# Scores and maxima as 64-row matmuls on two partition halves

**Profiler page.** One profiled execution on the slowest core, in us unless ns is written; L12 is line 12 of the kernel. 1 busy time (PEld: TensorE's weight loads), 2 busy tenths in 40 slices (PEclk: granted clock), 3 DMA queues, 4 the chain that ended last, 5 costly groups with the idle time before them and its releaser, 6 DMA issues.

```text
span 1015.0 us, 10759 instructions; the slowest of 8 cores (1010.6 to 1015.0 us)
## 1 busy us (share of the span) xinstructions
PE 953.5 (94%) x3796; PEld 452.5 (45%) x3796; DVE 779.8 (77%) x1247; ACT 496.0 (49%) x616; POOL 537.8 (53%) x312
## 2 busy tenths in 40 slices
PE   5898999999999999989989989999999999999997
PEld 2443465544344344334654436654343443343264
DVE  8688367779888988966667865587889988988563
ACT  6466412445545455454646662234545555455533
POOL 7523200788787787863211230028788787787410
PEclk8799999899999999999989999999999999999999
DMA  4000100000000000000000000000000000000001
GB/s 97 1 0 1 43 1 1 1 0 1 1 1 1 1 1 1 1 0 1 13 19 11 1 1 1 1 0 1 1 1 1 1 1 1 1 0 1 1 11 31
DMA packets 3045, 6.27 MB, mean 6 GB/s; under 512 B 1072, under 2 KB 1264, under 8 KB 2928
## 3 DMA queue, kind: packets, MB, share of 16 engines
q1 hardware_dynamic: 2768, 5.55, 2.4%
q10 hardware_dynamic: 224, 0.04, 0.0%
HBM read 3.49 MB, written 2.10 MB: 6 GB/s over the span
## 4 chain that ended last, share of the span: by engine, by line
PE 67%; DVE 24%; issue 5%; ACT 2%; POOL 1%; DMA 0%; ACTq 0%; DVEq 0%; POOLq 0%
PE acc L497 28%; PE work L497 24%; PE ring L497 15%; DVE mx L1229 9%; DVE mx L1290 3%; DVE octs L1261 2%; DVE pc L1348 2%; DVE wnum L1281 1%; DVE mx_cols L1241 1%; DVE inv L1341 1%; DVE mx_cols L1244 1%; DVE inv L1308 1%; PE acc L775 1%; DVE pooled L1268 1%; DVE y_pad L1356 1%
## 5 line engine op out<-in xcount | busy, mean ns | idle before, releaser
L1002 ACT ACTIVATE probs<-work 128x1024 f32<-128x1024 f32 x320 | 318.3, 1024 | 295.4 <-PE work L497 273.8
L462 POOL TENSOR_TENSOR duos<-probs 128x1024 f32<-128x1024 f32 x120 | 296.4, 2470 | 205.2 <-ACT probs L1002 195.2
L1229 DVE TENSOR_REDUCE mx<-ring 128x1 f32<-128x512 f32 x414 | 277.6, 686 | 51.3 <-PE ring L497 47.1
L497 PE MATMUL acc<-probs,pt_ct 128*64 128x512 f32 x1024 | 262.1, 612 | 0.8 <-DVE wnum L1281 0.8
L497 PE MATMUL ring<-keys,qs 128*128 128x512 f32 x530 | 227.5, 453 | 19.6 <-DVE keys L1502 7.1
L497 PE MATMUL work<-qs,keys 128*128 128x512 f32 x640 | 206.5, 410 | 1.3 <-ACT probs L1002 1.3
L469 POOL TENSOR_TENSOR quads<-duos 128x512 f32<-128x512 f32 x120 | 156.9, 1308 | 52.6 <-DVE octs L1261 40.7
L497 PEld LDWEIGHTS ring<-keys,qs 128*128 128x128 f32 x530 | 99.6, 193 | 186.4 <-DVE mx L1229 103.3
L497 PEld LDWEIGHTS work<-qs,keys 128*128 128x128 f32 x640 | 120.3, 194 | 56.0 <-issue 26.6
L497 PEld LDWEIGHTS acc<-probs,pt_ct 128*64 128x64 f32 x1024 | 56.8, 136 | 100.8 <-issue 82.1
L1290 DVE TENSOR_REDUCE mx<-ring 128x1 f32<-128x512 f32 x116 | 76.1, 686 | 18.9 <-PE ring L497 18.1
(11 more groups left out here) (136 smaller groups left out, 843.1 us busy)
## 6 DMA issues: line engine op xcount, KB each, us to landing
out<-octs SPq DMA_DIRECT2D x16, 128.0 KB, 2.3
x_in<-in_x SPq DMA_DIRECT2D x4, 256.0 KB, 4.9
x_in<-in_x SPq DMA_DIRECT2D x1, 1024.0 KB, 8.2
pc<-in_w_c SPq DMA_DIRECT2D x1, 576.0 KB, 5.3
pc<-in_w_c2p SPq DMA_DIRECT2D x1, 288.0 KB, 5.9
pc<-in_w_c2c SPq DMA_DIRECT2D x1, 288.0 KB, 6.6
idn<-in_ident SPq DMA_DIRECT2D x1, 64.0 KB, 5.4
wi<-in_w_in ACTq DMA_DIRECT2D x1, 32.0 KB, 3.8
```

The source lines that it names most:

```text
L462: nc.gpsimd.tensor_tensor(duos[:, :, :], probs[:, slot:slot + 2, :], probs[:, slot + 2:slot + 4, :], ALU.add).then_inc(duo_ready, 1)
L497: return nc.tensor.matmul(o, a, r, start=start, stop=stop)
L1002: nc.scalar.activation(probs[:, s % 8:s % 8 + 2, :], work[:, s % 4:s % 4 + 2, :], ACT.Exp).then_inc(exp_done, 1)
L1229: v.tensor_reduce(mx[:, par, lt, kc:kc + 1], ring[:, bank, :] if isinstance(bank, int) else bank, AX.X, ALU.max).then_inc(max_done, 1)
```

**Old kernel.**

- median of 3 runs: 1015.83 us (1015.74 to 1015.93)
- profiled execution, span of the slowest core: 1015.0 us
- spans of the 8 cores: 1010.6 to 1015.0 us
- TensorE busy: 953.5 us, 94%
- VectorE busy: 779.8 us, 77%
- GpSimd busy: 537.8 us, 53%
- ScalarE busy: 496.0 us, 49%
- chain of waits: TensorE / VectorE: 67% / 24%

**Task.**

```python
# layer 0: 4096 queries, 1024 keys (max-pooled), 8 rows deep
beta = softmax(einsum('bcs,bct->bst', theta, phi), axis=-1)
o = einsum('bct,bst->bcs', g, beta)
x = gamma * einsum('oc,bchw->bohw', w_o, o) + x
# layer 1: p = relu(bn(conv3x3(x))), then 4096 queries, 4096 keys, 8 rows deep
energy = einsum('nlo,nom->nlm', q, k)
attn = softmax(energy, axis=-1)
p = gamma_pa * einsum('ncm,nlm->ncl', v, attn) + p
# a branch with channel attention beside it, two more 3x3 convolutions, the sum, a 1x1 output
```

**Patch.** The keys are kept in two halves of the partitions: `keys` is half as wide, with key tiles of one kind in rows 0 to 33 and of the other in rows 64 to 97. The queries of both layers are written to `qall` rows 0 to 63, and a DMA copies rows 0 to 33 to rows 64 to 97. A score or maximum matmul takes 34 rows of one half, and a pair of scores takes one half each, beginning with the half that the last maximum did not use. `row` writes the maxima into `qall` in place, once for each half; `qs` and `stage` are gone. The first 24 of the 32 first maxima of layer 1 in each image, which lie between convolution taps, use all 128 rows with a copy of the queries padded by zeros (`q_pad`).

```diff
-UNIT_TAPS = (9, 12, 15)
+UNIT_TAPS = (11, 13, 16)
-ACT_STEP0 = "t e0 e1 h e2 r e3 y"
+ACT_STEP0 = "e0 e1 h e2 r e3 y"
...
+HALF = 64
+ROWS_K = 34
+QK_ROWS = 96
...
-        keys = sb("keys", [P, L], F32R)
-        qall = sb("qall", [P, L])
-        qs = sb("qs", [P, 3, CHUNK], F32R)
+        keys = sb("keys", [P, L // 2], F32R)
+        qall = sb("qall", [P, L], F32R)
+        q_pad = sb("q_pad", [P, 2, CHUNK], F32R)
...
+        def key_tile(layer, q, h):
+            return 4 * h + q if layer == 0 else 8 * (q // QT) + QT * h + q % QT
+        def half_rows(h):
+            return slice(HALF * h, HALF * h + ROWS_K)
...
+            def copy_queries(b, layer, c):
...
+                q = qall[half_rows(0), chunk(c)].bitcast(F32)
+                sp.dma_start(qall[half_rows(1), chunk(c)].bitcast(F32), q).then_inc(q_twice[n % 2], 16)
+                if layer == 1 and c == 0:
+                    for h in range(2):
+                        sp.dma_start(q_pad[half_rows(h), h, :].bitcast(F32), q).then_inc(q_padded, 16)
...
-            fills += [(qall[32:C, :], 0.0), (keys[C:P, 0:KEYS[0]].bitcast(F32), 1.0)]
+            fills += [(keys[C:P, 0:CHUNK].bitcast(F32), 1.0)]
...
+            half_given = [1]
+            def halves():
+                return (0, 1) if half_given[0] else (1, 0)
+            def tile_max(c, lt, kc, bank):
+                h, cols = kc % 2, chunk(kc // 2)
+                half_given[0] = h
+                mm(bank, qall[half_rows(h), bass.ds(c * CHUNK + lt * P, P)],
+                   keys[half_rows(h), cols]).then_inc(smax_ready, 1)
...
             def score_pair(b, layer, c, par, q):
                 pe.wait_ge(exp_done, pair_no(b, layer, c, q + 1))
-                for t in (2 * q, 2 * q + 1):
-                    last = mm(work[:, t % 4, :], keys[:, t * P:(t + 1) * P], qs[:, par if layer else c % 3, :])
+                for h in halves():
+                    last = mm(work[:, (2 * q + h) % 4, :], keys[half_rows(h), q * P:(q + 1) * P],
+                              qall[half_rows(h), chunk(c)])
                 last.then_inc(scores_ready, 1)
...
-                nc.scalar.copy(qs[32:34, c % 2 if layer else c % 3, :],
-                               ring[MX_COL:MX_COL + 2, bank, :]).then_inc(row_in, 1)
+                for h in range(2):
+                    last = nc.scalar.copy(qall[HALF * h + 32:HALF * h + ROWS_K, chunk(c)],
+                                          ring[MX_COL:MX_COL + 2, bank, :])
+                last.then_inc(row_in, 1)
...
-            def stage(b, layer, c):
-                nc.scalar.copy(qs[0:C, c % 2 if layer else c % 3, :], qall[0:C, chunk(c)]).then_inc(staged, 1)
```

More of the change, by code:

```diff
@@ L113 @@
             "w14")
-ACT_STEP1 = "t r e0 k e1 e2 e3 e4 e5 e6 e7 e8 e9 e10 e11 y e12 e13 e14 e15"
+ACT_STEP1 = "r e0 k e1 e2 e3 e4 e5 e6 e7 e8 e9 e10 e11 y e12 e13 e14 e15"
 DVE_STEP1 = "u u u u k u u a3 u u u u u n0 u u u n1 n2 u n3 u n4 u u u u n5 u u u a0 u u y u u u a1 u u u u f a2"
@@ L173, in build @@
         proj_p = sb("proj_p", [P, C])
-        wqk = sb("wqk", [P, C])
+        wqk = sb("wqk", [P, P])
         w1 = sb("w1", [P, 2, TAPS, P], F32R)
@@ L179, in build @@
         bn = sb("bn", [P, 2, 6])
-        bqk_m = sb("bqk_m", [C, 1])
+        bqk_m = sb("bqk_m", [QK_ROWS, 1])
         bv_g = sb("bv_g", [C, 1])
@@ L190, in build @@
         ones = sb("ones", [P, 32])
-        keys = sb("keys", [P, L], F32R)
-        qall = sb("qall", [P, L])
-        half_a, half_b = qall[C:P, 0:CHUNK], qall[C:P, CHUNK:2 * CHUNK]
-        qs = sb("qs", [P, 3, CHUNK], F32R)
+        keys = sb("keys", [P, L // 2], F32R)
+        qall = sb("qall", [P, L], F32R)
+        q_pad = sb("q_pad", [P, 2, CHUNK], F32R)
         pooled = sb("pooled", [P, KEYS[0]])
@@ L201, in build @@
         quads = sb("quads", [P, 4, CHUNK])
+        half_a, half_b = quads[0:C, 0, :], quads[0:C, 1, :]
         octs = sb("octs", [P, 4, CHUNK])
@@ L212, in build @@
         inv = sb("inv", [P, CHUNK])
-        theta = (wnum[0:32, :], inv[0:32, :])
+        theta = sb("theta", [C, 2, CHUNK])
         mx = sb("mx", [P, 2, QT, 8])
@@ L249, in build @@
         gt_copied = sem("gt_copied")
-        staged = sem("staged")
+        pads_zeroed = sem("pads_zeroed")
+        q_twice = [sem(f"q_twice{i}") for i in range(2)]
+        q_padded = sem("q_padded")
         smax_ready = sem("smax_ready")
@@ L324, in mix_no, with copy_no @@
             return b * (NCH + 1) + c
+        def copy_no(b, layer, c):
+            return (2 * b + layer) * NCH + c
+        def key_tile(layer, q, h):
+            return 4 * h + q if layer == 0 else 8 * (q // QT) + QT * h + q % QT
+        def half_rows(h):
+            return slice(HALF * h, HALF * h + ROWS_K)
         def chunk(c):
@@ L370, in _ @@
                     .then_inc(x_part_in[i], 16)
+            def copy_queries(b, layer, c):
+                n = copy_no(b, layer, c)
+                if n == 0:
+                    sp.wait_ge(pads_zeroed, 1)
+                if layer == 0:
+                    sp.wait_ge(theta_split, b * NCH + c + 1)
+                else:
+                    sp.wait_ge(queries_split, b * NCH + c + 1)
+                if n >= 2:
+                    sp.wait_ge(q_twice[n % 2], n // 2 * 16)
+                q = qall[half_rows(0), chunk(c)].bitcast(F32)
[3 more added lines that the diff above has]
+                        sp.dma_start(q_pad[half_rows(h), h, :].bitcast(F32), q).then_inc(q_padded, 16)
             loads = ((idn[:], ident), (proj_y[0:C, :], ident[0:C, 0:C]), (proj_y[C:96, :], w_o0),
@@ L386, in store @@
                         .then_inc(out_stored[k % 2], 16)
+            for c in range(NCH):
+                copy_queries(0, 0, c)
             for b in range(B):
@@ L392, in _ @@
                     sp.dma_start(x_in[0:C, :], x[b + 1]).then_inc(x_loaded, 16)
-                for k in range(NCH // 2):
-                    store(b, k)
+                for c in range(NCH):
+                    copy_queries(b, 1, c)
+                for c in range(NCH):
+                    if c % 2 == 1 and c >= 3:
+                        store(b, (c - 3) // 2)
+                    if b + 1 < B:
+                        copy_queries(b + 1, 0, c)
+                store(b, NCH // 2 - 1)
             for s in out_stored:
@@ L403, in _ @@
             fills = [(x_in[C:P, i * L // X_PARTS:(i + 1) * L // X_PARTS], 0.0) for i in range(1, X_PARTS)]
-            fills += [(qall[32:C, :], 0.0), (keys[C:P, 0:KEYS[0]].bitcast(F32), 1.0)]
-            later = [(keys[32:C, KEYS[0]:L].bitcast(F32), 1.0), (keys[C:P, KEYS[0]:L].bitcast(F32), 1.0)]
+            fills += [(keys[C:P, 0:CHUNK].bitcast(F32), 1.0)]
+            later = [(keys[32:C, CHUNK:L // 2].bitcast(F32), 1.0), (keys[C:P, CHUNK:L // 2].bitcast(F32), 1.0)]
             for pad in (y_pad, c_pad):
@@ L424, in split_theta @@
                 pool.wait_ge(theta_copied, b * NCH + c + 1)
-                nc.gpsimd.tensor_tensor(qall[0:32, chunk(c)].bitcast(F32R), theta[c % 2], coarse[0:32, c % 2, :],
+                nc.gpsimd.tensor_tensor(qall[0:C, chunk(c)], theta[:, c % 2, :], coarse[0:C, c % 2, :],
                                         ALU.subtract).then_inc(theta_split, 1)
@@ L501, in _, with copied, max_unit @@
             pe.sem_inc(ones_done, 1)
[L503 to L511, removed]
+            half_given = [1]
+            def halves():
+                return (0, 1) if half_given[0] else (1, 0)
+            def copied(b, layer, c):
+                n = copy_no(b, layer, c)
+                pe.wait_ge(q_twice[n % 2], (n // 2 + 1) * 16)
+            def tile_max(c, lt, kc, bank):
[3 more added lines that the diff above has]
+                   keys[half_rows(h), cols]).then_inc(smax_ready, 1)
+            def max_unit(c, u, bank):
+                n = TILES[1] // QT
+                tile_max(c, u // n, u % n, bank)
             def bank0_free(b, had):
@@ L537, in unit0 @@
                 if n % TILES[0] == 0:
-                    pe.wait_ge(staged, step_no(b, 0, c) + 1)
+                    copied(b, 0, c)
                 if n in (0, QT):
@@ L544, in unit0 @@
                 bank0_free(b, had)
-                mm(bank0(bank, step), qs[:, c % 3, lt * P:(lt + 1) * P],
-                   keys[:, kc * CHUNK:(kc + 1) * CHUNK]).then_inc(smax_ready, 1)
+                tile_max(c, lt, kc, bank0(bank, step))
             def max_row(b, layer, c, par, bank):
                 pe.wait_ge(mx_ready, step_no(b, layer, c) + 1)
+                if c == 0:
+                    copied(b, layer, 0)
                 for lt in range(QT):
@@ L599, in weigh_pair @@
                     pe.wait_ge(num_taken, b * NCH + (c + 1))
-                for t in (2 * q, 2 * q + 1):
-                    h = C * (t % 2)
+                for h in range(2):
+                    t = key_tile(layer, q, h)
                     w, bank = (gt[:, t, :], par) if layer == 0 else (pt_ct[:, t, 0:C], 0)
```

(64 more changed lines are left out.)

**After the run.** Slower: a run takes 6.2% more time than it did.

| | before | after |
|---|---|---|
| median | 1015.88 us | 1076.76 us |
| ratio of the times, 95% interval | | 1.062 (1.057 to 1.067) |
| profiled execution, span of the slowest core | 1015.0 us | 1083.5 us |
| mean granted clock, by core | 0.977 to 0.983 | 0.863 to 0.901 |
| TensorE busy | 953.5 us, 94% | 980.6 us, 91% |

A forecast was written before the change was run, and what follows sets the result against it. TensorE set the pace before; afterwards VectorE would bound layer 1's steps. Gains of 35 us in 14 steps with maxima, 6 in layer 0 and 2 in the last steps and start gave 1015.8 - 43 = 973 us, range 953 to 1002.

The forecast's parts named there:

- two row halves run at once: Score and maximum matmuls: neighbours on opposite row halves overlap, as column halves starting 0.01 us apart already do.
- some 26 of the 64 slots of a step: Layer 1 step, 32 scores and 32 maxima at 0.23 us: 26 vanish, about 6 us, TensorE falls to about 30.5.
- the forecast's slower case: Row halves don't overlap; array switches (0.05 us per group) and doubled copy add 1 to 1.5 us a step; 1035 us; slower 0.10.
- VectorE would be busy 95% of a step: Layer 1 steps with maxima: VectorE's 33.4 us makes a step 35.1 us, 2.5 less, in 14 steps: 35 us.
- In layer 0, a gain of 6 us: Sixteen short steps, VectorE busy 33.20 and TensorE 36.08 of 40 us, leave less room: 6 us.
- the second copy of the row of maxima on ScalarE: Second row copy on ScalarE is short and stays hidden, adding no time.
- the copies of the queries by DMA stay hidden: Copies by DMA start a step ahead and stay hidden, adding no time.

The follow-up runs named there:

- the 64-row kernel: The changed kernel with each half matmul, and the copies of the queries, on 64 rows instead of 34, halves still overlapping; 1018.80 us, 1.002 times the kernel before.

**Why the prediction was wrong.**

The main cause: matmuls on 34 rows, where the kernel used 128, make the chip grant TensorE half its clock for about a quarter of the span (an estimated 297 us on the slowest core, from its mean clock of 0.863; 47 us before). The change cut the mean granted clock from 0.98 to 0.89 (median of a die), and the time went from 1015.9 to 1076.8 us. Cutting the rows of the old kernel to 34, with nothing else changed and nothing overlapping, gave a clock near 0.81 and 1196.5 us; cutting them to 64 gave 0.94 and 1054.8 us. Giving the changed kernel 64 rows in each half, of which 30 add nothing to the result, brought the clock to 0.95 and the time to 1018.8 us. Of the 104 us between the forecast of 973 us and the measured time, 58 came back that way. The other 46 are a gain from the overlap that was forecast too large, new waits, and a clock still below that of the kernel before; no run prices each of them alone.

- That two row halves run at once, as two column halves already did, was right. Scores and maxima on opposite halves start within 0.01 us. With 34 rows the whole change, overlap included, makes 1196.5 into 1076.8 us; with 64 rows, 1054.8 into 1018.8 us. The Trainium skill, TensorEngine Tiling (Array Packing), section Key Properties, says that tiles operate independently; the common start agrees.
- That the clock would stay as it was is the step that failed, and it was not even written down: every duration in the sum was one at full clock. The changed kernel's first step of layer 1 took 46.5 us at a mean clock of 0.57, against 36.4 before, and in the middle of it TensorE was busy 10.00 of 10 us at half clock. It wasn't that fewer rows make a matmul slower: where the clock was full, a step took 37.3 us on 64 rows without overlap and 37.4 on 128.
- That some 26 of the 64 slots of a step (the times of one score or maximum matmul each) would vanish, 6 us of TensorE's time a step, was too much. With 64 rows and full clock TensorE's busy time fell from 36.23 to 32.88 us, 3.4 us. The timeline shows how little a group gives: three maxima and two score pairs took 1.70 us to the next weighing pair instead of 1.82, though two of the maxima started together with a score. A maximum alone before a weighing pair took 0.42 us where it took 0.32, 0.1 us that the change from row halves back to all rows seems to cost (not tested by itself), twice what the forecast's slower case allowed (0.05 us, a figure that no row of the kernel before showed).
- That VectorE would be busy 95% of a step, so that it takes 35.1 us, was another wrong term. At full clock the step took 36.7 us, VectorE busy 32.6 of them (89%), a gain of 0.7 us instead of 2.5. VectorE's work isn't spread evenly in a step: in the first third the chain of waits runs mostly through TensorE, in the rest mostly through VectorE, so that its share of the whole step stayed below the forecast. With VectorE's reductions cut to half of their columns (0.42 us each instead of 0.68) in both kernels, the gain of the overlap rose to 1.7 us a step (34.6 against 36.3).
- In layer 0, a gain of 6 us was expected. With 64 rows a steady step there took 9.8 us at full clock where it took 9.4 before. That the second copy of the row of maxima on ScalarE (0.58 us each) stays hidden was wrong: TensorE waited for these copies 9.4 us in all in the 64-row kernel and 6.7 us in the changed one, against 1.3 us before. They are not the whole reason, since with the shortened reductions TensorE waited as long for them (9.7 us) and a step of layer 0 took 8.5 us with the overlap and 8.6 without. A kernel with one copy alone wasn't tried.
- That the copies of the queries by DMA stay hidden was wrong by a little: TensorE stood 2.5 us for the first of them and 2.2 us for the two padded ones, after 5.81, 5.55 and 4.79 us on the chain of waits.
- The strongest way to the slower side was put as row halves that don't overlap, with a time of 1035 us. The halves overlap, and the time is beyond that. The right rival would have been the clock, whose mean of 0.977 on the slowest core put some 47 us at half even in the kernel before.

The Trainium skill, TensorE: Matmul & The Clock Gate, Part 1, says that the clock is gated by how busy TensorE has recently been. By that rule a TensorE without pauses keeps or soon regains its full clock, and the old kernel with its rows cut to 34 would have stayed near 1016 us. This case's traces differ: with TensorE busy 51.0 of 51.1 us a step on 34 rows the mean clock was 0.67, and with 36.2 of 37.4 us on 128 rows it was 1.00. The measurement decides: in this kernel the busy share in the profile doesn't tell the clock.

That VectorE's pace and TensorE's waits for it bring the clock down was tested and isn't the main cause: reductions over half of the columns in the changed kernel left the clock at 0.86 to 0.89. The time fell to 1050.0 us, 27 us less, but the same edit took 32 us off the old kernel, whose clock was 0.98.

**What to carry to other kernels.**

Rows that meet zeros in the other operand cost no time of their own here (37.3 us a step on 64 rows, 37.4 on 128) and kept the clock up (0.98 on 128, 0.94 on 64, 0.81 on 34), so before a matmul is cut to fewer rows, ask what the granted clock will do and try the cut alone. When two halves are to overlap, try them filled with rows up to 64, which took 58 us off here. And a second engine at 88% busy may already be the limit: follow the chain of waits inside one step to see in which part it binds, rather than dividing its busy time by a hoped-for share.

**What the runs showed of the hardware.**

- The granted clock depended on the number of rows that the score and maximum matmuls address, with the operands of the added rows zero on one side and one on the other: means of 0.98, 0.94 and 0.81 for 128, 64 and 34 rows without overlap, and 0.95 and 0.89 for two overlapping halves of 64 and 34.
- A half-clock stretch held for 20 us under a TensorE that never paused (0.50 throughout 206.9 to 226.9 us in the changed kernel, 10.00 of 10 us busy).
- Two matmuls on opposite row halves start within 0.01 us of each other, but seven matmuls in a group, with two such common starts, still took 1.70 us where they took 1.82 on all 128 rows.
- One core's clock differs from another's with the same program: 0.863 to 0.901 and 1051.7 to 1083.5 us in one execution, so that the slowest core, and with it the metric, is set by how the clock falls on eight cores.
